# Another order of the prelude, early comparisons by head, and denominator terms on GpSimd, in a graph-attention kernel

**Profiler page.** The page is one execution under the profiler, slowest core; times in us unless marked ns, Lnnn a source line. Parts: engine busy times, 40 slices in busy tenths (PEclk is TensorE's granted clock), DMA queues, the critical chain, the costliest instruction groups (busy, mean ns, idle before and its releaser), DMA issues.

```text
span 267.6 us, 11449 instructions; the slowest of 8 cores (263.1 to 267.6 us)
## 1 busy us (share of the span) xinstructions
PE 227.3 (85%) x5335; PEld 220.3 (82%) x5335; DVE 229.8 (86%) x303; ACT 214.8 (80%) x198; POOL 7.7 (3%) x20
## 2 busy tenths in 40 slices
PE   2799937449977998999899999998999799899970
PEld 1649837449977997999899999998999799898970
DVE  2457598789999999999999999999999978843785
ACT  1267761899999999999999999999999999941120
POOL 1004000000000000000000000000000000000121
PEclk9999995958999999999999999999999999999997
DMA  6994471300654444444455545544544454440011
GB/s 130 277 319 163 162 263 55 121 38 4 167 150 159 162 159 159 162 159 160 159 166 172 201 164 192 211 172 134 189 159 159 157 165 159 159 162 2 5 35 46
DMA packets 12751, 39.73 MB, mean 148 GB/s; under 512 B 1056, under 2 KB 3488, under 8 KB 12704
## 3 DMA queue, kind: packets, MB, share of 16 engines
q1 hardware_dynamic: 12416, 39.00, 43.9%
q10 hardware_dynamic: 288, 0.00, 0.1%
HBM read 38.47 MB, written 0.52 MB: 146 GB/s over the span
## 4 chain that ended last, share of the span: by engine, by line
PE 69%; ACT 11%; DVE 9%; issue 5%; DMA 4%; SPq 0%; POOLq 0%; DVEq 0%; POOL 0%; ACTq 0%
PE ps L325 41%; PE ps L329 20%; ACT masks L371 8%; PE ps L296 4%; PE ps L305 3%; DVE masks L457 2%; DMA adj_f<-in_xT 2%; DMA adj_f<-in_adj 2%; DVE masks L447 2%; DVE feat L468 1%; DVE val L461 1%; ACT feat L378 1%; DVE feat L499 0%; PE ps L283 0%; ACT L406 0%
## 5 line engine op out<-in xcount | busy, mean ns | idle before, releaser
L325 PE MATMUL ps<-feat,masks 128*128 128x66 f16 x4096 | 197.7, 195 | 20.5 <-DVE masks L457 7.8
L325 PEld LDWEIGHTS ps<-feat,masks 128*128 128x128 fp8e4 x4096 | 182.1, 99 | 19.7 <-issue 11.4
L371 ACT ACTIVATE masks<-d_rows,s_all 128x1024 fp8e4<-128x1024 f32 x134 | 179.7, 1554 | 1.1 <-PE ps L329 1.0
L329 PE MATMUL ps<-feat,adj_f 128*128 128x132 f16 x1024 | 146.8, 225 | 3.6 <-issue 3.6
L447 DVE TENSOR_SCALAR masks<-d_rows,s_all 128x1024 fp8e4<-128x1024 f32 x122 | 92.5, 863 | 3.8 <-ACT d_rows L392 3.6
L457 DVE TENSOR_TENSOR masks<-masks,adj_f 128x2048 f32<-128x2048 f32 x32 | 74.0, 2313 | 9.4 <-DMA adj_f<-in_adj 7.1
L329 PEld LDWEIGHTS ps<-feat,adj_f 128*128 128x128 fp8e4 x1024 | 67.1, 98 | 6.2 <-issue 6.2
L296 PE MATMUL ps<-w_ext,adj_f 128*128 128x136 f32 x128 | 18.0, 301 | 2.3 <-DMA adj_f<-in_xT 1.7
L461 DVE TENSOR_TENSOR val<-hs,wgt_n 128x1024 f32<-128x1024 f32 x16 | 20.0, 1252 | 0.0
L468 DVE TENSOR_TENSOR feat<-val,feat 128x1024 f16<-128x1024 f32 x16 | 20.0, 1252 | 0.0
L384 ACT ACTIVATE hs<-ps 128x408 f32<-128x408 f32 (+1 forms) x24 | 9.6, 473 | 12.6 <-PE ps L296 12.6
(11 more groups left out here) (56 smaller groups left out, 43.3 us busy)
## 6 DMA issues: line engine op xcount, KB each, us to landing
adj_f<-in_adj SPq DMA_DIRECT2D x32, 1024.0 KB, 5.2
adj_f<-in_xT SPq DMA_DIRECT2D x8, 512.0 KB, 10.3
xb<-in_x_own SPq DMA_DIRECT2D x1, 512.0 KB, 14.0
out_rows<-hs SPq DMA_DIRECT2D x4, 128.0 KB, 1.8
w_nat<-in_w_nat SPq DMA_DIRECT2D x1, 64.0 KB, 2.3
w_ext<-in_w_t SPq DMA_DIRECT2D x1, 64.0 KB, 3.2
bias_rows<-in_bias SPq DMA_DIRECT2D x1, 64.0 KB, 14.0
att<-in_att_src ACTq DMA_DIRECT2D x1, 0.5 KB, 2.2
```

The costliest lines, as they stand in the source:

```text
L325: pe.matmul(ps[:, t, h * HALF:(h + 1) * HALF], m_f8[:, slot, nodes, h], feat[:, jt, h, level * HALF:(level + 1) * HALF], start=jt == 0 and ...
L329: mm = pe.matmul(ps[:, t, ALONE:SUMS], a_f8[:, slot, nodes, 3], by_level[:, jt, level, 1, :, :], start=False, stop=jt == NT - 1 and level ...
L371: op = act.activation(m_f8[:, i % RING, :, h], d_rows[:, h, :], ACT.Sigmoid, bias=s_all[:, i, h:h + 1], saturate=False)
```

**Timings so far.**

- median of 3 runs: 268.15 us
- profiled execution, time / span of the slowest core: 269.3 / 267.6 us
- spans of the 8 cores: 263.1 to 267.6 us
- TensorE matmul busy: 227.3 us (85%)
- VectorE busy: 229.8 us (86%)
- ScalarE busy: 214.8 us (80%)
- GpSimd busy: 7.7 us (3%)
- PE in slices of 1/40 of the span: 2799937449977998999899999998999799899970
- DVE in the same slices: 2457598789999999999999999999999978843785
- ACT in the same slices: 1267761899999999999999999999999999941120

**Reference program.**

```python
h = (x @ W.T).reshape(8192, 4, 32)                 # x is 8192 x 128, 4 heads of 32
a_src = sum(h * att_src, -1); a_dst = sum(h * att_dst, -1)
C = a_src[None, :, :] + a_dst[:, None, :]
tau = adj.T[..., None] * exp(maximum(0.2 * C, C))  # adj is 8192 x 8192, zeros and ones
w = tau / sum(tau, axis=1)
z = einsum('mnh,nhf->mhf', adj.T * w, h).reshape(8192, 128) + bias
out = layernorm(x + z)                             # over the 128 features
```

**Modification.** The three lists have another order, and comparisons can be split by head. The destination rows are made in the order of heads 3, 2, 1, 0, all ahead of the rough terms. An item `f` on VectorE compares head 3 of one tile as soon as that head's row is copied; `f0` to `f7` stand in the prelude, and `compare` then leaves head 3 of those tiles out. The heads that ScalarE takes in tiles 0 to 7 go from 2, 0, 2, 2, 3, 2, 2, 2 to 2, 2, 1, 2, 2, 2, 2, 1. ScalarE does `c0`, `c1` and `c2` ahead of its load of the Exp table, where it did `c0`. The second `keep_edges` and the pieces 2 and 3 (`m`, `h`, `x`) move from the loop into the prelude, and `val` has three buffers. The denominator terms of tiles 16 to 63 go from VectorE to GpSimd. The loads of the own rows and the bias, and the addition of the two on GpSimd, come later.

```diff
-VALS = 2
+VALS = 3
-FIRST_PIECES = {4: 2, 6: 3}
-PE_ORDER = "p0 s0 d0 d1 s1 d2 s2 d3 s3 p1 s4 p2 s5 p3 s6 s7 t p4 b p5 p6 p7".split()
-ACT_ORDER = "S p0 d0 d1 d2 d3 c0 p1 p2 p3 E p4 e0 q p5 p6 h0 h1 p7 e1 e2 e3 S c2 c3".split()
-DVE_ORDER = "l0 l1 t0 l2 l3 l4 c0 l5 l6 l7 a b g c1 w0 m0 m1 k0 x0 x1 t1 r1 w1 c2 t2 r2 w2 t3 r3 w3 c3".split()
+PE_ORDER = "p0 d0 d1 d2 d3 s0 s1 s2 s3 s4 p1 s5 s6 s7 p2 p3 t p4 b p5 p6 p7".split()
+ACT_ORDER = "S p0 d0 d1 d2 d3 c0 p1 c1 p2 c2 p3 E e0 p4 p5 e1 h0 p6 h1 p7 q e2 h2 e3 S c3 h3".split()
+DVE_ORDER = ("l0 l1 l2 t0 l3 f0 f1 l4 f2 f3 l5 l6 c0 l7 c1 c2 a f4 k0 b t1 f5 g f6 t2 w0 r1 m0 m1 w1 r2 m2 x0 t3 r3 x1 x2 "
+             "w2 c3 m3 w3 k1 x3 f7").split()
+ROW_HEADS = (3, 2, 1, 0)
+EARLY_ROUNDS = 2
+BY_POOL = (2, 3)
 ACT_HEADS = (2, 2, 2, 2, 3, 2, 2, 2)
-FIRST_HEADS = (2, 0)
+FIRST_HEADS = (2, 2, 1, 2, 2, 2, 2, 1)
...
         def pieces_at(i):
-            if i in FIRST_PIECES:
-                return (FIRST_PIECES[i],)
             n = i // 4 + 2
             return (n,) if i >= 8 and i % 4 == 0 and n < NPIECE else ()
...
-            sp.dma_start(xb[:, :, :], x_own.rearrange("(t p) k -> p t k", p=P)).then_inc(own_in, 16)
-            sp.dma_start(bias_rows[:, :], bias.rearrange("(a n) -> a n", a=1).to_broadcast([P, HF])).then_inc(own_in, 16)
...
+                if r == RING // ROUND - 1:
+                    sp.dma_start(xb[:, :, :], x_own.rearrange("(t p) k -> p t k", p=P)).then_inc(own_in, 16)
+                    sp.dma_start(bias_rows[:, :], bias.rearrange("(a n) -> a n", a=1).to_broadcast([P, HF])).then_inc(own_in, 16)
...
+            for k, g in enumerate(BY_POOL):
+                tiles = slice(GROUPS[g][0] * CHUNK, GROUPS[g][1] * CHUNK)
+                last = by_kind[:, :, :, tiles, :, FO]
+                gp.wait_ge(exps, g + 1)
+                for kind in range(2):
+                    op = gp.tensor_scalar(wgt_s[:, kind, tiles, :], wgt[:, kind, tiles, :], FEATURE_SCALE, 1.0, ALU.mult, ALU.mult)
+                op.then_inc(den_step, 1)
+                gp.wait_ge(den_step, 2 * k + 1)
+                for kind in range(2):
+                    op = gp.tensor_copy(last[:, 0, kind, :, :], wgt_s[:, kind, tiles, :])
+                op.then_inc(den_step, 1)
+                gp.wait_ge(den_step, 2 * k + 2)
+                for kind in range(2):
+                    op = gp.tensor_tensor(last[:, 1, kind, :, :], wgt_s[:, kind, tiles, :], last[:, 0, kind, :, :], ALU.subtract)
+                op.then_inc(den_by_pool, 1)
+            gp.wait_ge(masks_ready, NR)
             gp.wait_ge(own_in, 32)
...
+            def comparison(i, h):
+                if h not in rows_there:
+                    dve.wait_ge(d_copied, rows_needed(h))
+                    rows_there.add(h)
+                return dve.tensor_scalar(m_f8[:, i % RING, :, h], d_rows[:, h, :],
+                                         s_all[:, i, h:h + 1], 0.0, ALU.add, ALU.is_gt, saturate=False)
+            def compare_last_head(i):
+                dve.wait_ge(s_ready, group_of(i) + 1)
+                comparison(i, HEADS - 1)
+                early.add(i)
...
-                if i == 0:
-                    dve.wait_ge(d_copied, HEADS * NH)
-                for h in range(act_heads(i), HEADS):
-                    op = dve.tensor_scalar(m_f8[:, i % RING, :, h], d_rows[:, h, :],
-                                           s_all[:, i, h:h + 1], 0.0, ALU.add, ALU.is_gt, saturate=False)
+                for h in range(act_heads(i), HEADS - (i in early)):
+                    op = comparison(i, h)
...
+                if g in BY_POOL:
+                    dve.wait_ge(wgt_ready, g + 1)
+                    return
...
-                if i % ROUND == 0 and i > EARLY_STEPS - ROUND:
+                if i % ROUND == 0 and i // ROUND > EARLY_ROUNDS:
                     keep_edges(i // ROUND - 1)
```

More of the change, by code:

```diff
@@ L121, in gat_resnorm @@
         d_of = hs[:, 0:DT, HF + HEADS:EXT]
+        wgt_s = w_rep[:, :, :].rearrange("p h (a b) -> p (h a b)", a=1).rearrange("p (k t h) -> p k t h", k=2, h=HEADS)
         hs_flat = hs[:, :, :].rearrange("p t k -> p (t k)")
@@ L167, in gat_resnorm @@
         den_done = sem("den_done")
+        den_step = sem("den_step")
+        den_by_pool = sem("den_by_pool")
         adj_in = [sem(f"adj_in{r}") for r in range(RING // ROUND)]
@@ L190, in by_scalar, with rows_needed @@
             return sum(act_heads(j) > 0 for j in range(i + 1))
+        def rows_needed(h):
+            return (ROW_HEADS.index(h) + 1) * NH
         def part(k):
@@ L298, in project, with destination_rows @@
                 mm.then_inc(proj_psum, 1)
-            def destination_rows(h):
+            def destination_rows(k):
+                if k == 0:
+                    pe.wait_ge(w_ready, 4)
                 for half in range(NH):
-                    n = h * NH + half
+                    n = k * NH + half
                     if n >= 3:
                         pe.wait_ge(d_copied, n - 2)
-                    pe.matmul(ps[:, 3 + n % 3, :], w_rep[:, h, :], x_cols[:, 0, half * BANK:(half + 1) * BANK],
+                    pe.matmul(ps[:, 3 + n % 3, :], w_rep[:, ROW_HEADS[k], :], x_cols[:, 0, half * BANK:(half + 1) * BANK],
                               start=True, stop=True).then_inc(d_psum, 1)
@@ L342, in tile_ready @@
                         if jt == first * CHUNK:
-                            pe.wait_ge(den_done, 2 * (g + 1))
+                            if g in BY_POOL:
+                                pe.wait_ge(den_by_pool, BY_POOL.index(g) + 1)
+                            else:
+                                pe.wait_ge(den_done, 2 * (g + 1))
             pe.wait_ge(hs_copied, NCH)
@@ L386, in copy_projected, with copy_row @@
                 op.then_inc(hs_copied, 1)
-            def copy_row(h):
+            def copy_row(k):
                 for half in range(NH):
-                    n = h * NH + half
+                    n = k * NH + half
                     act.wait_ge(d_psum, n + 1)
-                    act.activation(d_rows[:, h, half * BANK:(half + 1) * BANK], ps[:, 3 + n % 3, :],
+                    act.activation(d_rows[:, ROW_HEADS[k], half * BANK:(half + 1) * BANK], ps[:, 3 + n % 3, :],
                                    ACT.Copy).then_inc(d_copied, 1)
@@ L438, in _ @@
             dve.tensor_scalar(slack_w[:, :], w_sums[:, HF:HF + HEADS], CUT, None, ALU.mult).then_inc(w_ready, 1)
+            rows_there = set()
+            def comparison(i, h):
[4 more added lines that the diff above has]
+                                         s_all[:, i, h:h + 1], 0.0, ALU.add, ALU.is_gt, saturate=False)
+            early = set()
+            def compare_last_head(i):
+                dve.wait_ge(s_ready, group_of(i) + 1)
+                comparison(i, HEADS - 1)
+                early.add(i)
             def compare(i):
@@ L542, in _ @@
                 {"t": terms, "r": relative, "w": weights, "m": multiply, "x": low, "c": compare, "k": keep_edges,
-                 "l": largest, "a": maxima, "b": maxima_of_all, "g": references}[what[0]](int(what[1:] or 0))
+                 "l": largest, "f": compare_last_head, "a": maxima, "b": maxima_of_all, "g": references}[what[0]](int(what[1:] or 0))
             EPI = 8
```

**Effect.** The kernel now needs 3.7% less time.

The changed kernel took 258.49 us (median of 4 runs, 257.89 to 259.46) beside 268.06 us for the kernel before; the ratio is 0.9625, with a 95% interval of 0.9588 to 0.9663.

What follows compares the result with a forecast made beforehand. TensorE bounds the end once tile 8 starts: 43.5 + 7.8 + 6 x 3.03 = 69.5 us instead of 79.85, about 10 us gained, less 1 us allowance, giving 259.0 us, range 256.8 to 263.0.

Steps and rivals of the forecast that it cites:

- What bounds the kernel: TensorE nearly alone from tile 8 on; tile 8 starting at 69.5 instead of 79.85 us gains about 10 us.
- The 1 us that the forecast took off: Allowance of 1 us against the gain, for a table load or a wait in the new order.
- ScalarE's gaps: Prelude idle time between 23 and 31 and between 39 and 48 us, to be filled with comparisons.
- smaller gaps: VectorE's other prelude idle times besides the 3.64 us before 20.46 us, to take comparisons; no size given.
- The walk through the lists: VectorE's and ScalarE's prelude orders summed with trace durations: low parts end at 43.5 us, fifth minimum at 69.
- The way to the other side: New order holds up maxima and last projections: products start 10 us or more later, 269 us or more; slower 0.02.
- the terms moved to GpSimd: Denominator terms leaving VectorE free it of some 3 us, counted in the sum for tile 8.
- 3.03 us a tile: TensorE's time for each tile after its first two, six of them before tile 8.

Runs made afterwards that it cites:

- ScalarE's part put back: Changed kernel with tile 1's comparison VectorE's alone again and ScalarE's of tile 2 behind its second Sigmoid table, heads split anew: 263.69 us.
- the wait for the maxima left empty: Changed kernel with comparisons of tiles 1 and 2, an early one of tile 4 and the first adjacency minimum behind the references again: 268.9 us.
- ScalarE's part alone: Kernel before, with ScalarE comparing heads of tiles 0, 1 and 2 ahead of its Exp table by the new split, VectorE's list unchanged: 266.8 us, ratio 0.9939.

**Why the prediction was right, and where it missed.**

The forecast was 259.0 us with a range of 256.8 to 263.0; the first runs gave 258.49 us. In a later session the same kernel took 263.56 us, just outside the range, for a reason the forecast had not considered (last point). The mechanism was right in the main; that the figure came within 0.5 us is in part luck, as the third and fourth points show.

- **What bounds the kernel: right.** It said that from tile 8 on TensorE sets the end, so that the gain is how much earlier tile 8 starts (VectorE takes the minimum of masks and adjacency for two tiles at once, and the fifth of these minima releases tile 8). TensorE's part from tile 8 to its last product is 178.7 us after and 179.5 us before, and tile 8 starts at 69.43 us and not at 79.85. The 1 us that the forecast took off for a table load or a wait in the new order did not appear behind tile 8.
- **The main cause: VectorE's waits in the prelude were filled with comparisons.** Between 10 and 60 us VectorE does 46.3 us of work where it did 35.8, and ScalarE 43.8 where it did 33.8, while the total work stays the same. VectorE's idle time ahead of its first comparison went from 6.3 us to 2.6, around the maxima from 4.0 to 1.1, for the exponentials from 1.5 to nothing and ahead of the second minimum from 2.2 to nothing. The forecast named the first of these (3.64 us of it) and ScalarE's gaps, and the rest only as smaller gaps. Tested by itself, the wait for the maxima is the largest part: with the comparisons of tiles 1 and 2, two early heads and the first minimum put back behind it, VectorE idled 6.2 us there, the products started 4.5 us later, tile 8 was released 4.5 us later, and the kernel took 268.9 us beside 263.56 us for the changed kernel. At equal clock its cores' spans were 3.3 to 4.4 us longer than those of the changed kernel, and still 6.4 us shorter than those of the kernel before: this wait is a third to near a half of the gain.
- **The walk through the lists: right within 1.6 us at each point, and within 0.1 us for the sum by luck.** It gave 43.5 us for the end of the first low parts (the products started at 42.25), 50.5, 57, 62.5 and 69 us for the ends of minima two to five (measured 48.98, 56.93, 62.00 and 68.21), and 69.5 us for tile 8 (69.43). VectorE has hardly any idle time after 28 us, so its times are plain sums of durations, and that is why the walk comes close. The 69.5 us, though, were summed as TensorE's own work from the first product on, with no wait in it. TensorE started 1.25 us earlier than that, and then waited 0.42 + 0.64 + 0.22 = 1.28 us: two misses that cancel. It was the fifth minimum, done at 68.21 us, and a low part behind it that released tile 8. The way to the other side, products 10 us later or more, was not taken: they started at 42.25 us beside 42.01.
- **The step that failed: the terms moved to GpSimd do not free VectorE of 3 us.** They take 2.6 us on VectorE when they are there (0.88 and 1.74 us in the run with them back). But beside GpSimd a single comparison took 1.23 us for 0.96, a product 1.36 for 1.22, a weight pair 0.74 for 0.49, a low part 1.32 for 1.21 and four comparisons 4.63 for 3.00, together 2.4 us. With the terms back on VectorE the kernel took 263.43 us, beside 263.56. The walk knew nothing of these 2.4 us and yet gave no minimum too early; so its other durations were too long, by an estimate of 2.5 to 3.2 us at minima three to five (the forecast less the measured end, with the 2.4 us added), and the two errors cancelled.
- **ScalarE's gaps: a condition, not a source.** Its comparisons alone, in the kernel before, gave 266.8 us beside 268.4, since VectorE was then late. Taken back from the changed kernel they made VectorE wait 2.28 us for the second minimum, and yet the kernel took 263.69 us beside 263.56: GpSimd's work fell into that wait, so that four comparisons took 3.03 us and not 4.63, and another split of heads left VectorE one comparison less later. What ScalarE's part is worth by itself was so not measured. Without the early comparisons by head the fifth minimum ended 2.4 us later; the time, 264.74 us, does not resolve this.
- **The clock: not considered.** The forecast took 3.03 us a tile of TensorE throughout. In the later session 58 of 80 core records of the changed kernel had a lower mean clock, with spans 5 us longer; on one such core it was 0.81 from 50 to about 180 us. That halves the gain there, to 4.9 us.

The parts do not add up to the 10 us one by one: at the release of tile 8 the wait for the maxima is 4.5 us, the early heads 2.4, ScalarE's part 0.1 and GpSimd 0, the last two as sums of a loss and a saving. The remaining 3 us or so are the rest of the new order (the second minimum and the pieces for tiles 8 to 15 in the prelude, the order of rough terms and rows on TensorE, the later loads), which was not taken apart.

**What to carry to other kernels.**

Where several engines are nearly equally loaded and all are full later on, as here, the time lost in the prelude is not made up: list each engine's waits there, and put into each the work that needs nothing from what is being waited for, the longest round trip to another engine first. Such a change can be forecast by walking the lists with the durations of the trace, since no new work appears; here each point came within 1.6 us. Moving small pieces to GpSimd is worth its price only if VectorE is not doing the kind of work that the move slows down, or is waiting at that time. And a kernel made denser should be timed in more than one session.

**What the runs showed of the hardware.**

GpSimd at work stretches some of VectorE's operations and not others. Its timeline in the kernel after:

```profile
46.88 3.97 POOL L280 CAST feat<-w_rep 128x128 f16<-128x128 f32 x2
50.94 2.46 POOL L284 TENSOR_TENSOR feat<-w_rep,feat 128x128 f16<-128x128 f32 x2
```

VectorE's minimum over 2,048 elements from 46.69 us took 2.29 us beside the first of these, as later ones do alone (2.27 to 2.28), while the four comparisons from 50.14 us took 4.63 us and not 3.00. The cast itself took 3.97 us for two operations of 128 elements a partition, where the pair of half that size took 0.76 us. With ScalarE's part put back the same cast fell into an idle time of VectorE and took 1.34 to 1.37 us on the eight cores, against 3.96 to 3.98 in the changed kernel. So beside the minimum the cast took 2.6 us longer, and the minimum kept its time. The Trainium skill, "SBUF — State Buffer", section "SBUF: two separate sides", says that VectorE and GpSimd share one pair of ports, which a VectorE instruction of certain forms, such as one with two inputs in SBUF, or a GpSimd instruction takes for its whole length, whoever starts first, while the other waits. The trace agrees for the cast, which fits having waited for the minimum's 2.29 us; the stretched comparisons fit it too, but no run here separates the ports from another cause. Not all of it fits: in that same run a minimum that started at 49.14 us, 0.8 us before GpSimd's subtraction ended at 49.91 (core 4), took 2.55 us, where it took 2.49 with no work on GpSimd, so no wait of 0.8 us shows there.

TensorE's granted clock has a level between the full and the half: 0.81, from about 50 us on, held while TensorE was busy 40.00 of 40 us, and back at 1.00 by 180 us under the same load. It comes by pairs of cores (0 and 1, 2 and 3, and so on). In the last session 58 of 80 core records of the changed kernel had a mean clock below 0.94, and 62 of 80 with the wait for the maxima left empty, against 8 of 152 for the kernel before, beside which they ran; on the other chip the kernel before had 0 of 104 and ScalarE's part alone 2 of 80. In its first four runs the changed kernel had none in 32. The two kernels that nearly never had it pause 7.27 and 5.83 us after their first two tiles on the cores read; whether the pause is what spares them was not tried. The Trainium skill, "TensorE: Matmul & The Clock Gate", section "Seeing it yourself", tells of a peak-current limiter that holds a whole die at 13/16 of the clock while the load lasts. The 0.81 of the trace agrees with 13/16; that it took pairs of cores and ended with the load still on does not, and the trace decides.
